# One first load exchanged for three, one rounding moved two places, ten constant products added, in a two-layer kernel

## The chip, the cores and the metric

The kernel runs on one core of one Trainium2 chip. The metric is the device time of the whole program in microseconds: the median of several runs, and beside it one execution that the hardware profiler recorded. The span of a profiled execution is the time from its first to its last instruction; its own time is a little longer.

## What is computed

The reference takes x (4 batches of 256 rows and 256 columns) through four residual stages: an attention-like stage against a context, a gated feed-forward stage with 2:4 sparsity, a latent attention stage with 16 heads, and a mixture of experts. Cut to what matters here:

```python
# stage 1: cross attention with the context k_v
kv  = k_v @ W_k.T + b_k
out = einsum('bij,bjd->bid', layernorm(x), kv)
sim = einsum('bid,bjd->bij', out, kv) * scale
sim = (sim - mean) * rsqrt(var + eps) * gamma + beta
x   = x + softmax(sim)
# stage 2: gated feed-forward
h = silu(layernorm(x) @ w_gate) * (layernorm(x) @ w_up)
x = x + sparsify_2to4(h) @ w_down
# stage 3: its weight products do not depend on x
q_r = ((layernorm(x) @ Wq.T) @ w_kc_q) @ W_qr
...
```

The products of stage 3's weights among each other are called folding: for each pair of heads, G is the product of w_kc_q (kcqT) and W_qr (qr), T that of G and W_kr (krB), M that of Wq and T, and N that of w_kc_kv and Wo.

## The kernel before

**The form of the work.** Everything is laid out by hand. Each engine has one list of calls, written out in the order in which it works through them, and each call waits on semaphores before its first instruction. SyncE (SP) issues all loads, in one list (lines 310 to 343 for the first part). TensorE's list begins at line 1812, ScalarE's at 745, VectorE's at 1223, GpSimd's (POOL) at 513. An engine never goes on to a later call while an earlier one waits. Most large products are made in three passes: a number is split into a rounded high part and the remainder, and high times high, low times high and high times low are added up. ScalarE writes the high part (the names with `_high`, tiles ending in H), VectorE subtracts it from the original and writes the low part (`_low`, tiles ending in L).

**The first 30 us.** For each batch, VectorE and GpSimd take the layer normalisation's statistics (`ln_start`, `ln`), ScalarE or VectorE normalises (`ln_normalise`, `ln_finish`), TensorE transposes (`ln_transpose`), and the two halves XH and XL are written. The context is multiplied by its weights twice (`kvT_product`, `kv_product`, with c = 0 and 1 for the two halves of the batches). `out_product(b)` (line 1560) makes the first product of batch b, `out_high(b)` and `out_low(b)` write it into outS, and `sim_product(b)` (line 1569) multiplies it by the keys; it waits for `out_low(b)`. `sim_start`, `sim`, `sim_normalise`, `sim_finish`, `sim_softmax` and `sim_update` are the normalisation and softmax of the result, on VectorE, POOL, ScalarE and so on in turn.

**The gate weights.** `w_load(j)` (line 273) loads one of four pieces (512 KB) of the gate and up weights into the tile stage. `w_high(j)` on ScalarE (line 635) waits for it and writes WH; `w_low(j, t)` on VectorE (line 1103) waits for `w_high(j)` and writes half a piece of WL. The first product that reads them is `gate(0, 0)` (line 1647, through `ffn`, line 1638), after `ln_transpose(4)` and the folds G0, G1, T0, T1, M0, N0, N1.

**The folding weights.** `qr_load(c)` and `kcq_load(c)` (lines 281 and 284) load four heads each; `fold("G0")` on TensorE waits for both of c = 0 (line 1589). `fold_out("G0")` on ScalarE copies the result out, and `fold("T0")` goes on from it.

**Constant products.** `keep_busy(n)` (line 1523) multiplies a tile of ones by itself twice, into a bank that nothing reads; the number n serves only to tell the calls apart (the first waits for the tile). The profile counts two instructions for each product.

**The three lists around the change.** SP: x(0), key, ident, x(1), x(2), kr(0), gain (gamma and beta), then w(0), qr(0), x(3), kcq(0), w(1), w(2), wo(0) and so on. ScalarE: `kv_high(0)`, `ln_high(0)`, `kvT_high(0)`, `out_high(0)`, `ln_high(1)`, then `w_high(0)`, `kv_high(1)`, `out_high(1)`, `sim_normalise(0)`, `fold_out("G0")`, `ln_normalise(2)`, `kvT_high(1)`, `sim_softmax(0)`. TensorE: `sim_product(0)`, `kv_product(1)`, `out_product(1)`, `kvT_product(1)`, then `fold("G0")`, `keep_busy(11)`, `sim_product(1)`, `fold("T0")`, `ln_transpose(2)`. VectorE's list, which stays as it is, reads here:

```python
            sim_start(0)
            w_low(0, 0)
            kv_low(1)
            ln_start(2)
            sim_finish(0)
            out_low(1)
            ln_start(3)
            w_low(0, 1)
            sim_start(1)
```

Of the kernel before, what the change touches and what calls it, by code (L numbers as in the profile page):

```python
# [64 lines left out]
def two_layers(nc, ins, out):  # L65
    with ExitStack() as ctx:
# [195 lines left out]
        def _(sp):  # L262
# [7 lines left out]
            def x_load(b):  # L270
                sp.dma_start(X[:, 2 * b:2 * b + 2, :], ins["x"][b].rearrange("(t p) d -> p t d", p=P)).then_inc(ld_x[b], 16)

            def w_load(j):
                sp.dma_start(stage8[:, :, j % 2, j // 2, :],
                             ins["wgu"].rearrange("p (t s c m) -> p t s c m", t=2, s=2, c=2)[:, :, j % 2, j // 2, :]).then_inc(ld_wgu[j], 16)

            def gain_load():
                sp.dma_start(gamma[:, :], ins["gamma"].partition_broadcast(P)).then_inc(ld_gb, 16)
                sp.dma_start(beta[:, :], ins["beta"].partition_broadcast(P)).then_inc(ld_gb, 16)

            def qr_load(c):
                sp.dma_start(qr[0:96, :, 4 * c:4 * c + 4], ins["qr"][:, :, 4 * c:4 * c + 4]).then_inc(ld_fold[c], 16)

            def kcq_load(c):
                sp.dma_start(kcqT[0:96, :, 4 * c:4 * c + 4], ins["kcqT"][:, :, 4 * c:4 * c + 4]).then_inc(ld_fold[c], 16)
# [28 lines left out]
            x_load(2)  # L314
            kr_load(0)
            gain_load()
            w_load(0)
            qr_load(0)
            x_load(3)
            kcq_load(0)  # L320
            w_load(1)
            w_load(2)
            wo_load(0)
# [260 lines left out]
        def _(act):  # L584
# [9 lines left out]
            def ln_high(n):  # L594

                act.wait_ge(ln_T, n + 1)
                if n >= 2:
                    xin_done(act, n - 2)
                act.activation(XH[:, n % 2, :, :], bank[:, ln_bank(n), :].rearrange("p (t s) -> p t s", t=2),
                               ACT.Copy).then_inc(ln_hi, 1)  # L600
# [6 lines left out]
            def kv_high(c):  # L607
                act.wait_ge(kv_ready, c + 1)
                act.activation(KVH[:, 4 * c:4 * c + 4, :], bank[:, 2 + c, :].rearrange("p (g d) -> p g d", g=4),
                               ACT.Copy).then_inc(kv_hi, 1)  # L610

            def out_high(b):
                act.wait_ge(out_ready, b + 1)
                if b >= 1:
                    act.wait_ge(sim_ready, b)
                act.activation(outS[:, :], bank[:, 4, 0:S], ACT.Copy).then_inc(out_hi, 1)

            def sim_normalise(b):

                act.wait_ge(sim_rstd, 2 * b + 2)  # L620
                if b >= 2:
                    act.wait_ge(x_done, b - 1)
                for it in range(TT):
                    last = act.activation(simn[b % 2][:, it, :], bank[:, 5, it * S:(it + 1) * S], ACT.Identity,
                                          bias=means[:, b % 2, it:it + 1], scale=nrstds[:, b % 2, it:it + 1])
                last.then_inc(sim_norm, 1)
# [8 lines left out]
            def w_high(j):  # L635
                act.wait_ge(ld_wgu[j], 16)
                act.activation(WH8[:, :, j % 2, j // 2, :], stage8[:, :, j % 2, j // 2, :], ACT.Copy).then_inc(w_hi, 1)
# [109 lines left out]
            kvT_high(0)  # L747
            out_high(0)
            ln_high(1)
            w_high(0)  # L750
            kv_high(1)
            out_high(1)
            sim_normalise(0)
            fold_out("G0")
            ln_normalise(2)
# [757 lines left out]
        def _(pe):  # L1513
# [9 lines left out]
            def keep_busy(n):  # L1523

                if n == 0:
                    pe.wait_ge(dummy_set, 1)
                for _ in range(2):
                    pe.matmul(bank[:, 6, 0:P], spare[:, :], spare[:, :], start=True, stop=True)
# [18 lines left out]
            def kvT_product(c):  # L1547
                if c == 0:
                    pe.wait_ge(ld_kv, 32)
                pe.matmul(bank[:, c, :], WkA[0:65, :], ctxA[0:65, c * 512:(c + 1) * 512], start=True, stop=True).then_inc(kvT_ready, 1)  # L1550
# [9 lines left out]
            def out_product(b):  # L1560

                pe.wait_ge(ln_lo, b + 1)
                pe.wait_ge(kv_lo, b // 2 + 1)
                if b >= 1:
                    pe.wait_ge(out_lo, b)
                three(bank[:, 4, 0:S], [(KVH[:, 2 * b + j, :], KVL[:, 2 * b + j, :], XH[:, b % 2, j, :], XL[:, b % 2, j, :])
                                        for j in range(2)]).then_inc(out_ready, 1)
# [13 lines left out]
            def fold(steps):  # L1581

                for step in steps.split():
                    i = int(step[1:])
                    late, first = i >= EARLY, i in (0, EARLY)
                    at = FOLD_BANKS[late][step[0]]
                    if step[0] == "G":
                        if i % 2 == 0:
                            pe.wait_ge(ld_fold[i // 2], 16 * 2)
                        if first:  # L1590
                            pe.wait_ge(*((out_lo, NB) if late else (kvT_lo, 1)))
                        else:
                            pe.wait_ge(fN_out if late else fG_out, i)
                        for a in range(2):
                            for c in range(2):
                                last = pe.matmul(bank[64 * c:64 * c + 64, at, 0:HK], qr[0:96, a, 2 * i + c, :],  # L1596
                                                 kcqT[0:96, a, 2 * i + c, :], start=(a == 0), stop=(a == 1))
                        last.then_inc(fG, 1)
                    elif step[0] == "N":
                        if i % 2 == 0:  # L1600
                            pe.wait_ge(ld_wo[i // 2], 16 * 2)
                        if late:
                            pe.wait_ge(fG_out, i + 1)
                        elif first:
                            pe.wait_ge(kvT_lo, 2)
                        else:
                            pe.wait_ge(fN_out, i)
                        for c in range(2):
                            h = 2 * i + c
                            last = pe.matmul(bank[64 * c:64 * c + 64, at, 0:D], kckv[:, h, :], woT[:, h // 4 % 2, h % 4, :],  # L1610
                                             start=True, stop=True)
                        last.then_inc(fN, 1)
                    elif step[0] == "T":
                        pe.wait_ge(fG_out, i + 1)
                        if i % 2 == 0:
                            pe.wait_ge(ld_kr[i // 2], 16)
                        if first:
                            pe.wait_ge(*((sim_norm, NB) if late else (kv_lo, 1)))
                        else:
                            pe.wait_ge(fM_lo if late else fT_out, i)  # L1620
                        pe.matmul(bank[:, at, 0:P], Gs[i % 2][:, :], krB[:, i, :], start=True, stop=True).then_inc(fT, 1)
                    else:
                        pe.wait_ge(fT_out, i + 1)
                        if i % 2 == 0:
                            pe.wait_ge(ld_wq[i // 2], 16)
                        if not late:
                            if first:
                                pe.wait_ge(kv_lo, 2)
                            else:
                                pe.wait_ge(fM_lo, i)  # L1630
                        for t in range(2):
                            for c in range(2):
                                last = pe.matmul(bank[:, at, t * P + c * DC:t * P + (c + 1) * DC],  # L1633
                                                 wq[:, 2 * i + c, t * P:(t + 1) * P],
                                                 Ts[i % 2][:, c * DC:(c + 1) * DC], start=True, stop=True)
                        last.then_inc(fM, 1)
# [192 lines left out]
            kv_product(1)  # L1829
            out_product(1)  # L1830
            kvT_product(1)
            fold("G0")
            keep_busy(11)
            sim_product(1)
# [268 lines left out]
```

## Time and profile before

| what | value |
|---|---|
| median of 3 runs | 317.93 us (316.21 to 318.44) |
| the profiled execution's own time | 316.16 us |
| its span | 314.4 us |
| TensorE busy | 306.6 us, 98% |
| VectorE, ScalarE, GpSimd busy | 239.5, 189.7, 106.8 us |
| data moved | 35.06 MB |

In the rows, PE is TensorE's products, PEld its weight loads, DVE VectorE, ACT ScalarE, POOL GpSimd, SPq the issues of loads by SyncE. Times in the timeline and in the chain are microseconds from the span's start. `L1107` is line 1107 of the kernel. In brackets at the end of a timeline row stands how long the engine was idle before it and what ended the wait. An average over the span hides stages with different limits, so the rows come from the stretch around the change.

### The profile page before, as it was taken

The page shows a single profiled execution, that of the slowest core. Times are in us where ns is not written, and L with a number is a line of the kernel's source. Part 1 is how long each engine was busy: PE and PEld are TensorE (multiplying, and loading weights), DVE is VectorE, ACT ScalarE, POOL GpSimd, SP SyncE. Part 2 cuts the span into 40 slices and gives each one's busy share as a digit, 9 for nine tenths or more (in the row PEclk, how much of TensorE's full clock was granted, in tenths as well). Part 3 has the DMA queues.
Part 4 walks back from the last instruction along what each step waited for, and adds up shares of the span by engine and source line. Part 5 has one row for each costly group of instructions (what it writes and reads, how often), then busy time and mean ns, then how long its engine had stood idle before and what let it go on. Part 6 is the DMA issues. An engine that isn't in the chain of part 4 may idle for free.

```text
span 314.4 us, 6679 instructions
## 1 busy us (share of the span) xinstructions
PE 306.6 (98%) x2344; PEld 268.8 (86%) x2344; DVE 239.5 (76%) x562; ACT 189.7 (60%) x493; POOL 106.8 (34%) x230
## 2 busy tenths in 40 slices
PE   8889999999999999999999999999999999999995
PEld 8668799989999998888787878887778789999994
DVE  3898787994487998898856886878785475978763
ACT  2579676523425355668874698687765562767641
POOL 1263211030010452696775668354556001000000
PEclk9969999999999999999999999999999999999999
DMA  7999794000000300317777573174536200000001
GB/s 185 241 325 294 254 323 137 0 4 0 2 0 2 83 2 1 137 78 204 200 195 211 140 229 102 57 211 146 187 115 188 69 0 1 19 18 19 17 33 35
DMA packets 26479, 35.06 MB, mean 112 GB/s; under 512 B 7116, under 2 KB 20877, under 8 KB 26318
## 3 DMA queue, kind: packets, MB, share of 16 engines
q1 hardware_dynamic: 26446, 34.63, 36.7%
q8 instruction: 19, 0.31, 0.4%
q14 instruction: 14, 0.11, 0.1%
HBM read 25.19 MB, written 9.44 MB: 110 GB/s over the span
## 4 chain that ended last, share of the span: by engine, by line
PE 88%; DVE 4%; DMA 3%; POOL 2%; SPq 1%; issue 1%; ACT 1%; DVEq 0%; POOLq 0%
PE bank L1519 33%; PE bank L1753 9%; PE bank L1673 9%; PE bank L1743 8%; PE bank L1710 8%; PE bank L1723 4%; PE bank L1806 4%; DMA stage<-in_wgu 3%; PE bank L1633 2%; PE bank L1543 2%; PE bank L1809 2%; POOL P L509 2%; PE bank L1793 2%; PE bank L1610 1%; PE bank L1596 1%
## 5 line engine op out<-in xcount | busy, mean ns | idle before, releaser
L509 POOL TENSOR_SCALAR P<-P,rowrcp 128x256 f32<-128x256 f32 x128 | 59.9, 487 | 43.9 <-DVE rowrcp L1172 43.0
L707 ACT ACTIVATE P<-bank,negmax 128x256 f32<-128x256 f32 x128 | 59.0, 478 | 21.1 <-DVE negmax L1176 10.5
L1176 DVE TENSOR_REDUCE negmax<-bank 128x4 f32<-128x1024 f32 x32 | 38.5, 1210 | 4.0 <-PE bank L1710 3.9
L1519 PE MATMUL bank<-XH,WH 128*128 128x256 f32 x128 | 38.2, 298 | 0.0
L1519 PE MATMUL bank<-XL,WH 128*128 128x256 f32 x128 | 36.1, 282 | 0.0
L1519 PE MATMUL bank<-XH,WL 128*128 128x256 f32 x128 | 36.1, 282 | 0.0
L1743 PE MATMUL bank<-PT,KVN 128*64 128x256 f32 x256 | 31.2, 385 | 0.0
L1753 PE MATMUL bank<-NN,ctx 128*128 128x256 f32 x128 | 29.3, 383 | 0.0
L1673 PE MATMUL bank<-wd,hb 128*128 128x256 f32 x128 | 28.8, 381 | 0.0
L1753 PEld LDWEIGHTS bank<-NN,ctx 128*128 128x128 f32 x128 | 23.8, 190 | 3.6
L1673 PEld LDWEIGHTS bank<-wd,hb 128*128 128x128 f32 x128 | 23.9, 190 | 3.5 <-issue 0.4
L707 ACT ACTIVATION_READ_ACCUMULATOR P<-bank,negmax 128x1 f32 x128 | 26.8, 209 | 0.0
L1519 PEld LDWEIGHTS bank<-XH,WH 128*128 128x128 f32 x128 | 24.4, 191 | 2.1 <-issue 1.3
L1743 PEld LDWEIGHTS bank<-PT,KVN 128*64 128x64 f32 x256 | 17.1, 136 | 9.4 <-issue 1.4
L1519 PEld LDWEIGHTS bank<-XH,WL 128*128 128x128 f32 x128 | 24.4, 191 | 0.1
L1519 PEld LDWEIGHTS bank<-XL,WH 128*128 128x128 f32 x128 | 24.4, 191 | 0.0
L469 POOL TENSOR_SCALAR shift<-mv 128x2 f32<-128x2 f32 x8 | 3.1, 388 | 62.1 <-DVE mv L993 62.1
L1167 DVE STREAM_TRANSPOSE T<-P 128x1024 f32<-128x1024 f32 x16 | 19.8, 1240 | 4.1 <-POOL P L509 4.0
L1519 PE MATMUL bank<-WH,XH 128*128 128x384 f32 (+1 forms) x64 | 22.8, 356 | 0.0
L1519 PE MATMUL bank<-WH,XL 128*128 128x384 f32 (+1 forms) x64 | 21.8, 341 | 0.0
L1519 PE MATMUL bank<-WL,XH 128*128 128x384 f32 (+1 forms) x64 | 21.8, 340 | 0.0
L1710 PE MATMUL bank<-KRH,QH 64*128 64x256 f32 x128 | 20.8, 320 | 0.0
(149 smaller groups left out, 790.2 us busy)
## 6 DMA issues: line engine op xcount, KB each, us to landing
spill_area<-T SPq DMA_DIRECT2D x16, 512.0 KB, 2.8
PT<-spill_area SPq DMA_DIRECT2D x64, 128.0 KB, 3.0
stage<-in_wgu SPq DMA_DIRECT2D x4, 512.0 KB, 9.8
woT<-in_woT SPq DMA_DIRECT2D x4, 512.0 KB, 8.8
wq<-in_wq SPq DMA_DIRECT2D x4, 512.0 KB, 10.5
kcqT<-in_kcqT SPq DMA_DIRECT2D x4, 384.0 KB, 11.0
stageM<-in_gup SPq DMA_DIRECT2D x16, 96.0 KB, 2.7
X<-in_x SPq DMA_DIRECT2D x4, 256.0 KB, 4.2
```

Of the source, the lines that this page charges most:

```text
L509: last = pool.tensor_scalar(at, at, rowrcp[:, u % 4, h:h + 1], 1.0, ALU.mult, ALU.mult)
L707: last = act.activation(Pb[1][:, h, :] if u % 2 else Pb[0][:, :, :, h, :], at, ACT.Exp, bias=negmax[:, u % 4, h:h + 1], accum_out=rowsum[: ...
L1167: dve.transpose(Tb[w % 2][:].rearrange("p q t h s -> p (q t h s)"), Pb[0][:].rearrange("p q t h s -> p (q t h s)")).then_inc(t_out, 1)
L1176: dve.tensor_reduce(negmax[:, u % 4, :], bank[:, 2 * (u % 2):2 * (u % 2) + 2, :].rearrange("p a (h s) -> p (a h) s", h=2), AX.X, ALU.max, ...
L1519: last = pe.matmul(dst, a, m, start=(n == 0), stop=(n == 3 * len(pairs) - 1))
L1543: last = pe.transpose(bank[:, ln_bank(n), t * S + it * P:t * S + (it + 1) * P], XN[:, it, t * P:(t + 1) * P], ident[:, :])
L1673: last = pe.matmul(bank[:, 6, it * D:(it + 1) * D], hb[(2 * b + j // 4) % 4][:, j % 4, it * P:(it + 1) * P], wd[:, j, :], start=(j == 0), ...
L1710: last = pe.matmul(bank[:, 2 * (u % 2) + j, p * S:(p + 1) * S], q[b % 2][rows, 2 * quad + p, it * P:(it + 1) * P], k[rows, b * S:(b + 1) * S],
L1723: last = pe.transpose(bank[:, 4 + lt, h * P:(h + 1) * P], Pb[1][:, h, lt * P:(lt + 1) * P], ident[:, :])
L1743: last = pe.matmul(bank[64 * j:64 * j + 64, 6, c * S:(c + 1) * S], KVN[:, 2 * b + lt, :], PT[w % 3][:, :, :, lt, 2 * j + c, :].rearrange(" ...
L1753: last = pe.matmul(bank[:, out_bank(b, it), 0:D], ctxT[b % 2][:, pr, it * P:(it + 1) * P], NN[:, pr, :], start=(pr == 0), stop=(pr == NP - 1))
L1806: pe.matmul(bank[:, 6, 0:D], actT[t % 2][:, c, :], w[:, c, :], start=(c == 0 and w is dnH), stop=False)
```

## The change

Three lists are edited. On SP, the load of the first gate piece, `w_load(0)`, goes behind `qr_load(0)`, `x_load(3)` and `kcq_load(0)`. On ScalarE, `w_high(0)`, which rounds this piece, goes behind `kv_high(1)` and `out_high(1)`. On TensorE, five calls of `keep_busy` (ten products of constants) are added ahead of `fold("G0")`. VectorE's and GpSimd's lists are not edited.

```diff
@@ SP
             gain_load()
-            w_load(0)
             qr_load(0)
             x_load(3)
             kcq_load(0)
+            w_load(0)
             w_load(1)
@@ ScalarE
             ln_high(1)
-            w_high(0)
             kv_high(1)
             out_high(1)
+            w_high(0)
             sim_normalise(0)
@@ TensorE
             kvT_product(1)
+            keep_busy(15)
+            keep_busy(16)
+            keep_busy(17)
+            keep_busy(18)
+            keep_busy(19)
             fold("G0")
             keep_busy(11)
             sim_product(1)
```

## Rows read from the trace of the kernel before

**Rows 1.** The page: TensorE's busy time, granted clock in 40 slices, last chain.

```profile
PE 306.6 (98%) x2344; PEld 268.8 (86%) x2344; DVE 239.5 (76%) x562; ACT 189.7 (60%) x493; POOL 106.8 (34%) x230
...
PEclk9969999999999999999999999999999999999999
...
PE 88%; DVE 4%; DMA 3%; POOL 2%; SPq 1%; issue 1%; ACT 1%; DVEq 0%; POOLq 0%
```

**Rows 2.** The last chain in order of time: start us, us, what.

```profile
4.97 8.04 DMA stage<-in_wgu
...
13.04 1.07 ACT WH L637
...
14.13 0.55 DVE WL L1107
...
14.73 0.69 DVE KVL L1021
...
17.78 0.44 DVE outS L1026
...
18.27 1.23 PE bank L1577 x4
...
21.91 1.15 PE bank L1528 x4
...
24.64 0.71 PE bank L1519 x6
...
25.79 0.45 PE bank L1528 x4
```

**Rows 3.** Tile views of four loads, in order of issue: issue, time to landing.

```profile
L279 SPq DMA_DIRECT2D beta<-in_beta x1: 432/432/432, 4.5 to 4.5; - x1
...
DMA to landing us min/median/max: 6.7/6.7/6.7
...
L274 SPq DMA_DIRECT2D stage<-in_wgu x1: 686/686/686, 5.0 to 5.0; - x1
...
DMA to landing us min/median/max: 8.0/8.0/8.0
...
L285 SPq DMA_DIRECT2D kcqT<-in_kcqT x1: 576/576/576, 8.4 to 8.4; - x1
...
DMA to landing us min/median/max: 8.1/8.1/8.1
...
L274 SPq DMA_DIRECT2D stage<-in_wgu x1: 606/606/606, 9.0 to 9.0; - x1
...
DMA to landing us min/median/max: 8.6/8.6/8.6
```

**Rows 4.** Timeline of TensorE, 13 to 19 us: start us, us, instruction, idle before.

```profile
13.62 1.02 PE L1550 MATMUL bank<-ctxA,WkA 65*128 65x512 f32 x2
16.49 0.66 PE L1596 MATMUL bank<-kcqT,qr 96*64 96x128 f32 x8 [1.84 <-DMA kcqT<-in_kcqT]
```

**Rows 5.** Timeline of ScalarE, 13 to 20 us.

```profile
14.00 0.58 ACT L609 ACTIVATE KVH<-bank 128x512 fp32r<-128x512 f32 x1
14.48 0.38 ACT L616 ACTIVATE outS<-bank 128x256 fp32r<-128x256 f32 x1
15.06 1.02 ACT L624 ACTIVATE simn<-bank,means,nrstds 128x256 f32<-128x256 f32 x2 [0.21 <-POOL means L483]
...
18.60 1.09 ACT L590 ACTIVATE XN<-X,shift,rstd 128x256 f32<-128x256 f32 x2 [1.12 <-POOL shift L474]
```

**Rows 6.** Stretches of 1 us: busy by engine, TensorE's granted clock, DMA share.

```profile
12.00:13.00 1.00, 1.00 (x11) 1.00 (x10) 1.00 (x3) 0.00 (x0) 0.00 (x0) 1.00 1.08 274
...
17.00:18.00 1.00, 0.79 (x8) 0.52 (x4) 0.97 (x5) 0.28 (x1) 0.85 (x2) 0.84 1.08 390
18.00:19.00 1.00, 0.73 (x3) 0.74 (x4) 0.96 (x3) 0.40 (x1) 0.49 (x2) 0.50 1.03 355
...
24.00:25.00 1.00, 1.00 (x9) 1.00 (x8) 0.97 (x2) 1.00 (x2) 0.84 (x3) 0.75 1.11 251
```

## The prediction

> **What bounds the kernel now.** I read the page first, then the chain that ended last in order of time, then the loads' landings, then the three engines between 13 and 19 us, then the stretches with the granted clock.
>
> The page says that TensorE is busy 98% of the span and carries 88% of the last chain [rows 1]. So the kernel is a TensorE queue from some early moment on, and an edit among the first loads matters by one thing: how much sooner or later that queue gets going. The chain gives the moment. Until 18.27 us it is not TensorE: it is the load of the first gate weights, issued at 4.97 and landed at 13.01, then ScalarE's rounding of it into WH (13.04, 1.07 us), then VectorE's remainder into WL (14.13), then VectorE's own queue, KVL at 14.73 and so on to the remainder of outS at 17.78, and at 18.27 TensorE's sim_product(1). After that the chain stays with TensorE [rows 2]. The reader should notice that the WL step is on this chain although no product before the first gate reads WL. It is there because it stands ahead of kv_low(1) in VectorE's list.
>
> The visible stall is another one: TensorE stands idle 1.84 us until 16.49, where fold("G0") waits for kcqT [rows 4]. But sim_product(1), two places later, could not have started before VectorE's outS anyway. And the granted clock drops to 0.50 between 17 and 18 us and is back between 24 and 25 us [rows 6].
>
> **The loads.** One queue carries them all, and its engines are full in this stretch: DMA share 1.08 at 12 us, 1.08 at 17, 1.03 at 18 [rows 6]. Landings, issue plus time to landing: beta 4.5 + 6.7 = 11.2, the first gate piece 5.0 + 8.0 = 13.0, kcqT 8.4 + 8.1 = 16.45, the second gate piece 9.0 + 8.6 = 17.6 [rows 3]. They land in the order of issue, so the first gate piece costs 13.0 - 11.2 = 1.8 us of queue. Moved behind qr(0), x(3) and kcqT(0), it lets these three land 1.8 us earlier, kcqT at 14.65, and itself lands where kcqT did, at 16.45, which is 3.44 us later. Bounds: not before 13.0, as now, and not after the piece behind it, 17.6. I take 16.45, since the same bytes are ahead of it. SP only exchanges issues; what follows on SP has the same bytes ahead of it as before and I cost it at nothing.
>
> **ScalarE.** kv_high(1) and out_high(1) no longer stand behind w_high(0). Their products stand ahead of the one that starts at 13.62 [rows 4], the first's well ahead, so kv_high(1), 0.58 us, is done by about 13.7, and out_high(1) runs at 13.8 for 0.38, ending near 14.2 instead of 14.48 + 0.38 = 14.86 [rows 5]. That gain is worth nothing: both feed VectorE, whose list has w_low(0,0) ahead. Then w_high(0) waits for its load, 16.48 to 17.55. Behind it stands sim_normalise(0), which ran at 15.06 [rows 5] and now runs at about 17.57.
>
> **VectorE**, which the diff does not touch, is where the price is. w_low(0,0) waits for w_high(0): 17.58 instead of 14.13, 3.45 us later. Queued behind it are kv_low(1), ln_start(2), sim_finish(0) and out_low(1). None of them has a later release of its own (sim_normalise(0) ends at about 18.6, sim_finish(0) begins at 16.36 + 3.45 = 19.8), so all shift alike: outS from 17.78 to 21.23, sim_product(1) from 18.27 to 21.72. ScalarE shifts by the same: ln_normalise(2) waited until 18.60 for POOL's shift [rows 5], which comes out of ln_start(2); it moves to 22.05. From there every list is as before. ScalarE is busy 1.00 in each of the six rows from 19 to 25 us (the last stands in [rows 6]), so it cannot catch up, and the third out_product, 24.64 in [rows 2], goes to 28.1. Term: +3.45. Bounds from the landing: at 17.6 it would be +4.6. With a landing at 13.0 the new place on ScalarE alone still delays the rounding, to 14.2 + 1.06 = 15.26, against an end at 14.10 now, so +1.15.
>
> **The ten added products.** One pair takes 0.45 us at full clock and up to 1.15 at half [rows 2]. Five pairs: 2.25 us, from 14.64 (13.62 + 1.02 [rows 4]) to 16.9. fold("G0"), 0.66 us [rows 4], with kcqT there since 14.65, runs from 16.9, keep_busy(11) to 18.0, and then TensorE waits for outS until 21.72. They lie wholly in that wait and cost nothing. With the cover gone they would cost time only if they ran at half clock: five pairs 5.75, the fold twice 0.66, keep_busy(11) 1.15, from 14.64 to 22.86, which is 1.1 past 21.72. I take 0, since the clock is full at 14.6; bounds 0 and +1.1.
>
> **The clock.** They fill the 1.84 us, but a wait of 21.72 - 18.0 = 3.7 us opens two calls later, so the idle time isn't removed, it is doubled and moved. Before, the clock fell about 1.2 us after the idle ended and was low from 17.7 to 24.5: 0.16 + 6 x 0.50 + 0.25 = 3.4 us of full-clock work lost if TensorE is the bound throughout [rows 6]. In this execution nearly all of it fell ahead of 24.64, on products that waited for ScalarE and VectorE anyway. At the same distance from the new idle it would run from 22.9 to 29.7. There TensorE is the bound from 28.1, so 1.6 us at half speed lose 0.8; since TensorE idles again on ScalarE before 28, the fall may come later, and I take 1.0. Bounds 0 and 3.4.
>
> As the Trainium skill says (TensorE: Matmul & The Clock Gate, "What's actually happening"), the activity monitor's watch runs freely and does not restart with the kernel, so the same idle can slow different work from run to run. No single trace can show that; by it the whole 3.4 us could be lost, a rival below.
>
> **Sum.** 3.45 + 0 + 1.0 = 4.45 us on the profiled execution's 316.16 (span 314.4 and 1.76 around it): 320.6. That execution is faster than each of the three runs (316.21 to 318.44) and 1.77 under their median of 317.93. Part of the spread may be the clock's low stretch falling elsewhere, which my 1.0 holds already; so I add half of the 1.77, 0.9, and forecast 321.5.
>
> **Rivals.**
> 1. The shift alone, clock full where TensorE is the bound: 316.16 + 3.45 = 319.6. For it: before, the low stretch cost next to nothing in just this way. Against: the new idle is longer and later.
> 2. The low clock falls wholly on TensorE-bound work: 316.16 + 3.45 + 3.4 = 323.0. For it: the idle ends only 6 us ahead of the bound stretch, and with the moves of ScalarE more short idles come between. Against: the fall would have to come near 28 us, more than 6 us after the idle's end, where 1.2 was seen.
> 3. The other side, not slower: the ten products keep the clock full, and that pays for the wait. The chain has TensorE as its owner from 18.27 on, and 3.4 us of its work were lost to the half clock; given back whole, 316.16 + 3.45 - 3.4 = 316.2. It decides from the point where the products between sim_product(1) and the third out_product are bound by TensorE's speed and not by ScalarE's. Against: ScalarE is busy 1.00 in these rows, and the new idle invites its own fall.
> 4. The exchange of loads does not delay the gate piece: it lands at 13.0 still, only ScalarE's order counts, 316.16 + 1.15 = 317.3. Against: the DMA engines are full and the four landings in order.
>
> **How the numbers follow.** Forecast 0.45, rival 1 0.20, rival 2 0.15, rival 3 0.12, rival 4 0.08. A measurement of this kernel can tell about 1% (3.2 us) from no change. Slower by more: 0.36 of the forecast, 0.10 of rival 1 (3.45 stands right at the line), all 0.15 of rival 2: 0.61. Faster by more: 0.03 of rival 3 and 0.01 of rival 4: 0.04. Within: the other 0.35. The range takes in rivals 1, 2 and 4: from 317.3 up to 323.0 with 1.2 for the later landing, 324.2; rival 3, and a little above, stay outside.
>
> **What would show it.** In the changed profile: ScalarE's WH step starts near 16.5, released by the stage load; VectorE idles some 3 us ahead of its first WL; outS and the second sim product come near 21.2 and 21.7; TensorE has no idle ahead of fold("G0") and one of nearly 4 us ahead of sim_product(1); the granted clock is low in a stretch that starts after 20 us. WH starting before 15, or sim_product(1) before 20, would make the shift wrong; a low clock still from 17.7 to 24.5, or none, would make the clock term wrong.

## The result and the profile after

The changed kernel takes 320.37 us (median of 4 runs, 319.47 to 321.24), the kernel before 317.19 us beside it (4 runs, 316.21 to 318.44): ratio 1.0095, 95% interval [1.0071, 1.0119]. It is slower by 3.2 us, just under the 1% at which I had drawn the line; the larger chance, 0.61, stood on the far side of that line. The interval reaches over the line, so these runs do not decide between its two sides. The profiled execution took 319.47 us for a span of 317.7, against 316.16 and 314.4, so 3.31 us more.

The page of the changed kernel, the lines that answer to [rows 1]:

```profile
span 317.7 us, 6719 instructions
...
PE 308.1 (97%) x2364; PEld 270.6 (85%) x2364; DVE 239.1 (75%) x562; ACT 189.3 (60%) x493; POOL 107.1 (34%) x230
...
PEclk9989999999999999999999999999999999999999
...
PE 84%; DVE 3%; ACT 3%; DMA 3%; POOL 3%; SPq 2%; issue 2%; POOLq 0%; DVEq 0%
```

TensorE is 1.5 us busier in a span that is 3.3 us longer, although 2.4 us of products were added. The third digit of the granted clock rose from 6 to 8. A reader who stops at the clock's digit would take the change for a success.

The last chain in order of time, the part that answers to [rows 2] (start us, us, what):

```profile
7.02 9.32 DMA stage<-in_wgu
16.37 1.07 ACT WH L637
...
18.07 0.68 DVE KVL L1021
18.75 0.67 DVE st L990 x2
19.78 0.54 POOL shift L469
...
21.93 1.09 ACT XN L590 x2
...
30.91 0.66 PE bank L1543 x4
...
33.63 1.62 PE bank L1519 x12
```

The same load starts it, issued 2.05 us later and landed 3.3 us later, and the same VectorE queue carries it on, as far as `ln_start(2)` (st at 18.75). From there it goes over POOL to ScalarE's `ln_normalise(2)` (XN at 21.93) and on along ScalarE's list. It passes to TensorE only at 30.91; sim_product(1) is no longer on it. Tile views of the two loads that changed places, answering to [rows 3]:

```profile
L285 SPq DMA_DIRECT2D kcqT<-in_kcqT x1: 602/602/602, 6.4 to 6.4; - x1
...
DMA to landing us min/median/max: 8.9/8.9/8.9
...
L274 SPq DMA_DIRECT2D stage<-in_wgu x1: 1935/1935/1935, 7.0 to 7.0; - x1
...
DMA to landing us min/median/max: 9.3/9.3/9.3
```

kcqT lands at 6.4 + 8.9 = 15.3, 1.15 us earlier than before, and the gate piece at 16.3, where kcqT had landed.

Timeline of the changed kernel on TensorE, answering to [rows 4]; the last row is the first gate product:

```profile
13.93 1.02 PE L1550 MATMUL bank<-ctxA,WkA 65*128 65x512 f32 x2
14.79 2.39 PE L1528 MATMUL bank<-spare 128*128 128x128 f32 x20
17.12 0.66 PE L1596 MATMUL bank<-kcqT,qr 96*64 96x128 f32 x8
...
21.59 0.56 PE L1577 MATMUL bank<-KTH,outS 128*128 128x256 f32 x1 [3.17 <-DVE outS L1026]
...
33.56 0.39 PE L1519 MATMUL bank<-XH,WH 128*128 128x256 f32 x1
```

The wait of 1.84 us is filled, and one of 3.17 us opens two calls later. ScalarE and VectorE show why (answering to [rows 5]):

```profile
13.36 0.60 ACT L609 ACTIVATE KVH<-bank 128x512 fp32r<-128x512 f32 x1 [1.53 <-PE bank L1556]
14.13 0.38 ACT L616 ACTIVATE outS<-bank 128x256 fp32r<-128x256 f32 x1 [0.17 <-PE bank L1519]
16.37 1.06 ACT L637 ACTIVATE WH<-stage 128x1024 fp32r<-128x1024 f32 x1 [1.85 <-DMA stage<-in_wgu]
17.33 1.00 ACT L624 ACTIVATE simn<-bank,means,nrstds 128x256 f32<-128x256 f32 x2
```

```profile
17.46 0.69 DVE L1107 TENSOR_TENSOR WL<-stage,WH 128x512 fp32r<-128x512 f32 x1 [3.44 <-ACT WH L637]
18.07 0.68 DVE L1021 TENSOR_TENSOR KVL<-bank,KVH 128x512 fp32r<-128x512 f32 x1
...
21.11 0.43 DVE L1026 TENSOR_TENSOR outS<-bank,outS 64x256 fp32r<-64x256 f32 x1
```

KVH and outS are rounded early, at 13.36 and 14.13, and KVL, for which VectorE needs nothing but KVH, starts at 18.07: it stands behind WL, and VectorE was idle 3.44 us.

Stretches of 1 us, answering to [rows 6] (the granted clock is the third number from the end):

```profile
20.00:21.00 1.00, 0.00 (x0) 0.00 (x0) 0.96 (x5) 0.00 (x0) 0.84 (x3) 1.00 1.10 269
21.00:22.00 1.00, 0.41 (x2) 0.41 (x3) 0.94 (x5) 0.07 (x1) 0.81 (x2) 0.82 1.06 262
22.00:23.00 1.00, 1.00 (x6) 0.93 (x5) 0.96 (x4) 1.00 (x3) 0.30 (x1) 0.50 1.10 234
...
25.00:26.00 1.00, 0.86 (x8) 0.52 (x4) 1.00 (x3) 1.00 (x3) 0.91 (x3) 0.97 1.12 214
```

The clock falls as the new idle ends, near 21.6 (a row of 0.82 is low for the last 0.36 us), and is back at 25. No row before 21 us is below 1.00.

### The profile page after: what moved, and what is told of

Its sections match the earlier page's. It is cut to its first block, busy times and chain, and to the rows that moved or that the text cites. A ratio compares the mean times of both kernels' runs of the same rounds, so it can differ in the third digit from the quotient of the medians.

```text
span 317.7 us, 6719 instructions
## 1 busy us (share of the span) xinstructions
PE 308.1 (97%) x2364; PEld 270.6 (85%) x2364; DVE 239.1 (75%) x562; ACT 189.3 (60%) x493; POOL 107.1 (34%) x230
## 4 chain that ended last, share of the span: by engine, by line
PE 84%; DVE 3%; ACT 3%; DMA 3%; POOL 3%; SPq 2%; issue 2%; POOLq 0%; DVEq 0%
PE bank L1519 33%; PE bank L1753 9%; PE bank L1673 9%; PE bank L1743 8%; PE bank L1710 8%; PE bank L1723 4%; PE bank L1806 4%; DMA stage<-in_wgu 3%; PE bank L1633 2%; PE bank L1809 2%; POOL P L509 2%; PE bank L1793 2%; PE bank L1543 2%; PE bank L1610 1%; PE bank L1596 1%
```

## The experiments

Two theories stood against each other. Theory A is the prediction's: whatever stands behind the late piece in an engine's list is late with it. Rival B blames the products or the clock, rival C the exchange of loads by itself. "Over" means over the kernel before, which ran beside each group.

All profiled executions in one table, from the timelines' rows (us): the start of the first WH step, of sim_product(1), of the first gate product, the span, and the three distances between them. The profiled execution of the kernel before, 316.16 us, is faster than every other run of it on record (316.19 at best), so the table's differences to its first row are mostly larger than those of the medians.

| kernel | WH | sim(1) | gate | span | WH to sim(1) | sim(1) to gate | gate to end |
|---|---|---|---|---|---|---|---|
| before | 13.04 | 18.27 | 30.25 | 314.4 | 5.23 | 11.98 | 284.1 |
| changed | 16.37 | 21.59 | 33.56 | 317.7 | 5.22 | 11.97 | 284.1 |
| e7, changed again | 16.02 | 21.25 | 34.07 | 318.2 | 5.23 | 12.82 | 284.1 |
| e1, load first | 15.16 | 20.38 | 32.37 | 316.5 | 5.22 | 11.99 | 284.1 |
| e2, no products | 16.60 | 21.82 | 34.77 | 318.9 | 5.22 | 12.95 | 284.1 |
| e8, loads only | 16.23 | 21.45 | 33.43 | 317.6 | 5.22 | 11.98 | 284.2 |
| e11, wait filled | 16.05 | 21.28 | 33.25 | 317.3 | 5.23 | 11.97 | 284.1 |
| e3, products only | 12.85 | 19.71 | 31.98 | 316.1 | 6.86 | 12.27 | 284.1 |
| e4, WL later | 15.55 | 19.57 | 32.40 | 316.9 | 4.02 | 12.83 | 284.5 |
| e5, both later | 18.60 | 17.99 | 31.04 | 315.3 | | 13.05 | 284.3 |
| e6, all later | 20.10 | 19.49 | 32.24 | 316.8 | | 12.75 | 284.6 |
| e9, filled | 19.05 | 18.83 | 30.73 | 314.9 | | 11.90 | 284.2 |
| e10, filled, later | 18.28 | 18.07 | 29.91 | 314.7 | | 11.84 | 284.8 |

**e1_load_first.** The exchange of loads undone, the rest kept.

```diff
             gain_load()
+            w_load(0)
             qr_load(0)
             x_load(3)
             kcq_load(0)
-            w_load(0)
```

> The changed kernel with the load of the first gate piece put back ahead of the three others; the rounding's new place on ScalarE and the ten products stay. Theory A (VectorE's queue stands behind w_low(0,0), which waits for a load that lands 3.3 us later): WH starts right behind out_high(1), near 14.5, sim_product(1) near 19.5, and the kernel is 1.0 to 1.4 us slower than the one before (ratio 1.003 to 1.0045). Rival B (the ten products, or the clock that the new idle time lowers, make the difference): still about 3 us slower than before (ratio near 1.0095).

Measured 318.38 us against 317.2, ratio 1.0037 [1.0025, 1.005]: 1.2 us over. WH comes right behind out_high(1), and VectorE waits 1.80 us for it:

```profile
14.88 0.38 ACT L616 ACTIVATE outS<-bank 128x256 fp32r<-128x256 f32 x1
15.16 1.05 ACT L637 ACTIVATE WH<-stage 128x1024 fp32r<-128x1024 f32 x1
16.11 1.01 ACT L624 ACTIVATE simn<-bank,means,nrstds 128x256 f32<-128x256 f32 x2
...
16.24 0.69 DVE L1107 TENSOR_TENSOR WL<-stage,WH 128x512 fp32r<-128x512 f32 x1 [1.80 <-ACT WH L637]
```

The new place on ScalarE alone costs what the prediction's lower bound said (1.15); the exchange of loads makes the rest. The absolute times are 0.6 to 0.9 later than expected, because this execution's opening products took 6.33 us instead of 5.27 (last section). B is out for the two thirds of the loss that went away with the exchange.

**e8_loads_only.** The kernel before with the exchange of loads alone.

> The kernel before with the exchange of loads alone. Theory A: WH starts near 16.4 and the first WL step near 17.5, as in the changed kernel; VectorE's queue starts again at the same moment, so ScalarE's move bought nothing: 2.5 to 3.5 us over before (ratio 1.008 to 1.011). Rival F (the new place on ScalarE is what costs): below 1.5 us over.

Measured 319.33 us against 317.06, ratio 1.0072 [1.0045, 1.0099], 2.3 us over. That is a little below what was expected, but the interval holds the changed kernel's ratio. ScalarE now stands still for 4.56 us ahead of WH:

```profile
16.23 1.06 ACT L637 ACTIVATE WH<-stage 128x1024 fp32r<-128x1024 f32 x1 [4.56 <-DMA stage<-in_wgu]
```

The distances to sim_product(1) and to the first gate product are the changed kernel's to 0.01 us. So moving the rounding bought nothing: kv_high(1) and out_high(1) ran earlier for a VectorE that could not use them.

**e2_no_products and e3_products_only.** The ten products taken out of the changed kernel, and added alone to the kernel before.

```diff
 # e2: out of the changed kernel; e3: into the kernel before
             kvT_product(1)
-            keep_busy(15)
...
-            keep_busy(19)
             fold("G0")
```

> The changed kernel without the ten products. Theory A: sim_product(1) stays near 21.6 and the time stays 2.8 to 3.8 us over the kernel before (ratio 1.009 to 1.012); TensorE idles some 0.7 us ahead of the first fold and 5 us ahead of sim_product(1), and the granted clock falls earlier. Rival B with the products as the cause: back to the time before (ratio 1.000). Rival B with the clock as the cause: more than 4 us slower than before, as TensorE idles longer.

> The kernel before with the ten products alone. Theory A: they lie in the wait for kcqT; the first fold starts near 16.9 instead of 16.5, sim_product(1) stays near 18.3, and the time is within 0.5 us of before (ratio 0.998 to 1.002), a little below where the clock no longer falls. Rival B: 2 to 3 us slower (ratio near 1.008).

Without them the changed kernel is 2.4 us over: 319.62 against 317.2, ratio 1.0074 [1.0055, 1.0092]. Alone they change nothing: 317.2 against 317.2, ratio 0.9998 [0.9986, 1.001], although the mean granted clock was 1.0 in ten of e3's twelve runs and 0.989 or 0.995 in all 17 of the kernel before beside them. Their price and their worth are both below what can be measured here. In e3's profiled execution the first fold (18.19) and sim_product(1) (19.71) came 1.3 to 1.4 us later than expected, after a slow opening (last section). e2 came out a little under its expectation of 2.8 to 3.8 us, so the changed kernel was run once more among the later experiments.

**e7_changed_again.** The changed kernel beside the later experiments.

> The changed kernel once more, beside the others on the same chip, to be compared with e2_no_products (2.4 us over before). If the ten products are free, 2.4 to 3.3 us over before (ratio 1.0075 to 1.0105), within 0.6 us of e2_no_products; if they help by keeping the clock, less than 2 us over; if they cost, more than 3.4.

Measured 320.03 us against 317.06, ratio 1.0083 [1.0059, 1.0107]: 2.6 us over by the ratio, 3.0 by the medians, and its interval overlaps that of e2. By the ratios the two differ by 0.3 us, less than the 0.6 to 0.8 us that either is uncertain by, so no price of the products is seen. This execution also shows the clock term that the first profile did not have. Stretches of e7:

```profile
22.00:23.00 1.00, 0.48 (x4) 0.29 (x4) 0.96 (x4) 1.00 (x3) 0.58 (x2) 0.94 1.06 256
23.00:24.00 1.00, 1.00 (x8) 0.67 (x8) 0.87 (x4) 1.00 (x5) 0.84 (x2) 0.50 1.11 244
...
29.00:30.00 1.00, 1.00 (x8) 1.00 (x7) 0.46 (x2) 0.53 (x2) 0.00 (x0) 0.65 1.07 371
```

The clock was low from about 22.9 to 29.7, and the way from sim_product(1) to the first gate product took 12.82 us instead of 11.97: 0.85 us. In e2 it was low from about 20.4 to 30.6, and the way took 12.95 us, 0.98 more:

```profile
20.00:21.00 1.00, 0.00 (x0) 0.00 (x0) 0.97 (x4) 0.00 (x0) 0.91 (x2) 0.68 1.05 282
...
30.00:31.00 1.00, 1.00 (x9) 1.00 (x7) 0.36 (x1) 0.63 (x2) 0.00 (x0) 0.70 1.10 266
```

**e11_wait_filled.** Six more pairs in TensorE's wait for outS.

```diff
             keep_busy(11)
+            keep_busy(20)
...
+            keep_busy(25)
             sim_product(1)
```

> The changed kernel with six more pairs of products (2.7 us at full clock) behind keep_busy(11), in TensorE's wait for outS. It measures the clock term by itself. If the new idle time costs by the clock, as the prediction had it (1.0 us, 0 to 3.4), the granted clock stays full or falls once for a short while, and the time is 0.5 to 1.5 us below the changed kernel's: 1.5 to 2.5 us over the kernel before (ratio 1.005 to 1.008), with a narrower spread. If the clock costs nothing there, it stays 2.6 to 3.3 us over (ratio 1.0083 to 1.0105). The shift of sim_product(1), to about 21.6, stays in either case.

Measured 319.29 us against 317.18, ratio 1.0076 [1.0058, 1.0094]: 2.4 us over by the ratio, 2.1 by the medians. The granted clock was full in the profiled execution, and sim_product(1) to gate took 11.97. The ratio lies where the first expectation has it, but its interval overlaps e7's, so the total does not show the clock's price; the traces of the changed kernel, e7 and e2 put it at 0 to 1.0 us. The shift of the gate's start stays, with the clock full: it is no matter of the clock.

**e4_low_later.** The changed kernel with w_low(0,0) behind out_low(1).

```diff
             sim_start(0)
-            w_low(0, 0)
             kv_low(1)
             ln_start(2)
             sim_finish(0)
             out_low(1)
+            w_low(0, 0)
             ln_start(3)
```

> The changed kernel with w_low(0,0) on VectorE moved behind out_low(1). Theory A: VectorE no longer stops; kv_low(1) near 14.1; outS then waits for sim_normalise(0), which stands behind the rounding on ScalarE, and comes near 19.9; ln_normalise(2) goes back to about 18.6; the time is 0 to 1.5 us over before (ratio 1.000 to 1.005). Rival B: still about 3 us slower. Rival C (the exchange of loads itself costs, by what lands later behind them): still about 3 us slower too.

Measured 319.32 us against 317.2, ratio 1.0068 [1.0054, 1.0083], 2.1 us over. The intermediate times came as expected or better (KVL at 13.99, outS at 19.09, ln_normalise(2) at 17.95), the total missed. sim_product(1) moved from 21.59 to 19.57, but the gate only from 33.56 to 32.40. VectorE and ScalarE in e4:

```profile
17.55 0.69 DVE L1043 TENSOR_TENSOR simn<-simn,gamma 128x512 f32<-128x512 f32 x1 [1.93 <-ACT simn L624]
...
19.55 0.69 DVE L1107 TENSOR_TENSOR WL<-stage,WH 128x512 fp32r<-128x512 f32 x1
```

```profile
16.51 1.00 ACT L624 ACTIVATE simn<-bank,means,nrstds 128x256 f32<-128x256 f32 x2
...
23.17 1.09 ACT L590 ACTIVATE XN<-X,shift,rstd 128x256 f32<-128x256 f32 x2 [1.56 <-POOL shift L474]
```

sim_normalise(0) still stood behind the rounding on ScalarE (16.51), so VectorE waited 1.93 us for it ahead of outS; and WL now stood ahead of ln_start(3), so that ln_normalise(3) waited on POOL until 23.17. The expectation had counted the first of these, with outS even later, and not the second. The granted clock was also low in this execution, from about 25.0 to 28.4, while TensorE worked without a gap from 24.47 on; how much of the late gate is the clock's was not separated. What the total shows is that the late piece stands in the way in two lists, and that moving it a little in one is not enough.

**e5_both_later.** The rounding on ScalarE, too, moved out of the way.

```diff
 # ScalarE
             out_high(1)
-            w_high(0)
             sim_normalise(0)
             fold_out("G0")
             ln_normalise(2)
+            w_high(0)
 # VectorE: w_low(0, 0) now ahead of w_low(0, 1), both behind sim_start(1)
```

> The changed kernel (exchange of loads and ten products kept) with the rounding w_high(0) on ScalarE moved on behind ln_normalise(2), and w_low(0,0) on VectorE behind sim_start(1). Theory A, now with two queues (what is queued behind the late piece on VectorE, and on ScalarE too): no call of the first batches waits for the piece any more, sim_product(1) comes near 18, and the time is between 0.8 us under and 0.7 us over the kernel before (ratio 0.9975 to 1.002). Rival C (the exchange of loads costs by itself): about 3 us over, as before. Rival D (the rounding and the remainder now add 1.7 us of work in a stretch where both engines are busy throughout, so moving them only moves the price): 1.5 us over (ratio 1.005).

Measured 316.73 us against 317.06, ratio 0.9989 [0.9973, 1.0005]. The whole loss is gone with both loads still exchanged and the products still there: rival C is out, and so is D. This rests on the medians (12 runs against 24): the one profiled execution, with a span of 315.3 us and a low clock from about 24.3 to 27.8, is no faster than the fast first profile of the kernel before. Timeline of ScalarE in e5:

```profile
14.91 1.02 ACT L624 ACTIVATE simn<-bank,means,nrstds 128x256 f32<-128x256 f32 x2 [0.78 <-POOL means L483]
...
17.62 1.08 ACT L590 ACTIVATE XN<-X,shift,rstd 128x256 f32<-128x256 f32 x2
18.60 1.05 ACT L637 ACTIVATE WH<-stage 128x1024 fp32r<-128x1024 f32 x1
```

The rounding is 2.2 us later than in the changed kernel, at 18.60, and sim_product(1) starts ahead of it, at 17.99.

**e6_all_later, e9_filled, e10_filled_later.** Three attempts to win something from the freed lists. e6 also moves the next two roundings behind sim_normalise(2); e9 takes e5 and moves six of the ten products to TensorE's next wait and fold_low("M0") ahead of sim_finish(2); e10 adds to e9 the two roundings behind out_high(3).

```diff
 # e9, against e5: TensorE and VectorE
-            keep_busy(17) ... keep_busy(19)
             fold("G0")
...
             keep_busy(12)
+            keep_busy(17) ... keep_busy(19)
             fold("T1")
...
             out_low(3)
+            fold_low("M0")
             sim_finish(2)
-            fold_low("M0")
 # e10, against e9: ScalarE
             sim_normalise(1)
-            w_high(1)
-            w_high(2)
             out_high(2)
...
             out_high(3)
+            w_high(1)
+            w_high(2)
             sim_normalise(2)
```

> The same as e5_both_later, and the roundings of the second and third gate pieces, 2.0 us on ScalarE, moved from ahead of out_high(2) to behind sim_normalise(2). Theory A (ScalarE's list, not TensorE's, sets the time at which the first gate product can start): 1 to 2.5 us faster than the kernel before (ratio 0.992 to 0.997). Rival E (TensorE is the bound from 24 us on, as the last chain of the kernel before has it): no gain over e5_both_later.

> e5_both_later with the ten products divided: four ahead of the first fold, six ahead of fold(T1), where TensorE waited 2.3 us for ScalarE; and on VectorE fold_low(M0) ahead of sim_finish(2), behind which fold(M1) waited. If the remaining waits of the first 35 us are what held e5_both_later at the time before (theory A carried on), 0.5 to 1.5 us faster than the kernel before (ratio 0.995 to 0.9985). If TensorE's work alone is the bound from 24 us on, no faster (0.999 to 1.001).

> e9_filled with the roundings of the second and third gate pieces behind out_high(3), ahead of sim_normalise(2), where ScalarE waits for POOL. Theory A carried on (ScalarE's list sets the start of the first gate product): 1 to 2.5 us faster than before (ratio 0.992 to 0.997). If another call then waits in their place, as in e6_all_later, no gain over e9_filled, and the wait has to show on TensorE before 36 us.

e6: 317.82 us against 317.06, ratio 1.0019 [0.9994, 1.0044], no gain. The roundings ran from 33.26, and the copy of fold G2, on which TensorE's next folds wait, came behind them, so that TensorE waited 0.39 us for it at 35.57:

```profile
33.26 2.00 ACT L637 ACTIVATE WH<-stage 128x1024 fp32r<-128x1024 f32 x2
35.16 0.27 ACT L647 ACTIVATE Gs<-bank 128x128 f32<-128x128 f32 x1
```

The same fault in a new place. e9: 316.69 us against 317.18, ratio 0.9986 [0.9975, 0.9996], the only version that is faster than the kernel before, by some 0.4 us, a little less than expected and at the edge of what can be told; by the ratios it is some 3 us faster than the changed kernel. e10 starts the gate earliest of all, at 29.91, but loses it behind the gate (284.8 instead of 284.1; TensorE waits there for simn, which now stands behind the two roundings on ScalarE):

```profile
32.76 0.36 PE L1577 MATMUL bank<-KTH,outS 128*128 128x256 f32 x1 [0.58 <-ACT simn L624]
```

Its time is that of before, 317.32 against 317.18, ratio 1.0004 [0.9989, 1.0018].

## Why the prediction was right, and where it was off

**The price is VectorE's queue behind w_low(0,0).** Shown. The distance from the rounding's start to sim_product(1) is 5.22 or 5.23 us in seven profiled executions, whether the load, ScalarE's order or the products differ. It changes as soon as WL leaves that place (e4). It is longer, 6.86, in e3, where after a slow opening VectorE had no wait for WH and waited for simn instead. The term was 3.45 us; the first gate product came 33.56 - 30.25 = 3.31 later. The Trainium skill (TensorE: Matmul & The Clock Gate, "Architectural detail: the array is 16× 32×32, not 1× 128×128") calls ScalarE's and VectorE's queues strictly first in, first out; the trace agrees, with 3.44 us in which VectorE had KVH ready and did not take it. The prediction also had ScalarE's list behind the rounding (sim_normalise(0) at 17.57, measured 17.33) and gave it no price, rightly for this change; e4 shows that it holds the kernel up when VectorE's queue no longer does.

**Where TensorE becomes the bound was wrong.** The prediction took over the kernel before's chain, in which TensorE has the work from sim_product(1) on, and called TensorE the bound from the third out_product, put at 28.1. TensorE in the kernel before, and then in the changed kernel:

```profile
24.30 0.46 PE L1519 MATMUL bank<-XH,KVH 128*128 128x256 f32 x1
```

```profile
27.01 0.36 PE L1519 MATMUL bank<-XH,KVH 128*128 128x256 f32 x1
...
29.91 0.39 PE L1577 MATMUL bank<-KTH,outS 128*128 128x256 f32 x1 [0.23 <-DVE outS L1026]
...
30.91 0.66 PE L1543 MATMUL bank<-ident,XN 128*128 128x128 f32 x4 [0.27 <-ACT XN L590]
```

The third out_product came 2.7 us later and not 3.45, and TensorE still waited for VectorE and ScalarE behind it. What held is the other path that the prediction named, ln_normalise(2) at 22.05 and a ScalarE without a gap behind it: it started at 21.93, and from there to the first gate product it is 11.63 us, against 11.65 before (18.60 to 30.25). So in this execution the price went down ScalarE's list. That sim_product(1) moved by the same 3.3 us made the sum come out either way.

**The loads.** The gate piece was put at 16.45 and landed at 16.3. kcqT was put at 14.65 and landed at 15.3: the piece moved behind it did not free its whole 1.8 us. Nothing hung on that.

**ScalarE's earlier kv_high(1) and out_high(1) are worth nothing.** Shown by e8.

**The ten products cost nothing.** Right as far as can be told: e3 is within 0.4 us of the kernel before, and e2 and e7 differ by less than their uncertainty. They took 14.79 to 17.12 instead of 14.64 to 16.9, and the wait behind them was 3.17 instead of 3.7 us.

**It carries through to the end.** Right: from the first gate product to the end it is 284.1 us before and after.

**The clock term was the step that missed in the profiled execution.** I took 1.0. There the low stretch came earlier than the 22.9 that I had worked out and was shorter, and ended while TensorE still waited for others: 0. In e7 it lay where I had put it, 22.9 to 29.7, and cost 0.85 (worked out: 0.8). That both numbers fit is partly luck: the idle ended at 21.25 there and the clock fell 1.6 us behind it, not 1.2; in the first profile it fell within 0.1 us of the idle's end; and in e7 TensorE worked without a gap from 22.72 on, not from 28.1. That two executions of one kernel differ in this way agrees with what the prediction cites of the Trainium skill (TensorE: Matmul & The Clock Gate, "What's actually happening") on the monitor's watch. Rival 1, 319.6 us, came nearest to the profiled 319.47.

The runs without a trace have a mean granted clock on record, and in the changed kernel the time follows it: 319.47 us at 0.995 (the profiled one), 320.26 and 320.48 at 0.989, 321.24 at 0.984. In e8 four runs at 0.989 average 319.1 and three at 0.984 average 320.3. In the kernel before it does not: beside e8, ten runs at 0.989 and thirteen at 0.995 both average 317.2. So the term was about right for the changed kernel's median, 0.90 above its profiled execution, as far as mean clocks can show it. Rival 2's 3.4 us showed nowhere in the changed kernel; its slowest run is 1.8 over the profiled one.

**The half of 1.77 us added for the runs' median was argued badly.** The forecast of 321.5 is 1.1 above the median. The sum without the addition, 320.6, is 0.2 above it: what lifts the changed kernel's median over its profiled execution goes with the clock, which the 1.0 held already. In the kernel before, the spread comes from somewhere else (last section).

**Rival 3**, that the clock pays for the wait, falls with e11: the clock is full there, and the kernel is still 2.4 us slower. e3 says the same of the kernel before, where a full clock bought nothing. **Rival 4**, a load that lands as before, falls with the landing at 16.3; e1, which gives the load its old place, measured 1.2 us where rival 4 had 1.15.

## What to carry to other kernels

When a load or a producer is moved later, search every engine's list for the call that consumes it, not only the one that was moved along: an engine that works in order holds up everything behind the first late operand, however urgent that is. Before an idle stretch is filled, look at which wait ends last behind it; filling the nearer one moves the idle time and changes the clock's digit, not the end. A move is safe where the consumer's place in each list is later than the landing; in e5 it then cost nothing that could be measured, but a rounding moved away from one wait is soon ahead of another (e6, e10).

## What the runs showed that was not expected

The opening costs a different amount in each execution. The 32 instructions of the first products, the same in every kernel here, took 5.2 us in e5 and 6.7 in e6; last chains of these two:

```profile
0.99 5.20 PE bank L1528 x32
```

```profile
0.99 6.69 PE bank L1528 x32
```

Everything on TensorE behind them is later by the difference, but a load's landing is not: WH starts between 16.0 and 16.6 in the changed kernel, e2, e8 and e11, with openings between these ends. The changed kernel waits for the load anyway and so covers a slow opening, which the kernel before pays for: in e3, the kernel before with the products, an opening longer by 1.4 us (6.65 against 5.27) goes with a sim_product(1) later by 1.4 (19.71 against 18.27), although its WH step started at 12.85. This can be why the medians differ by a little less than the gate's starts plus the clock's term; it was not tried by itself, and what makes an opening slow stays open: the granted clock stands at 1.00 in its rows in e5 and in e6 alike.
